# Turning the heads and the row maxima through the score ring, with ScalarE and Pool taking the results

## The diff under test

VectorE no longer takes the turned results. Pool splits the maxima into the rounded part and the rest before they are transposed (both parts in one transpose of 32 columns), and scales the heads; ScalarE copies the turned maxima and heads out of PSUM; VectorE keeps the reciprocal of the sums, read from SBUF. The turn's place is a bank of the score ring at step 4 instead of a maxima slot at step 3. Heads are turned by a product with 36 chosen columns of the identity instead of a transpose. The ScalarE task moves from step 5 to 7, VectorE's from 6 to 2, and both rings are now laid out by a list.

```diff
-        K_TURN, K_ACT, K_DVE = 3, 5, 6
+        K_TURN, K_ACT, K_DVE = 4, 7, 2
...
+        score_ring, slot_ring = [], []
+        for s in range(FIRST, LAST):
+            u, kt = s // T, s % T
+            if has_max(s):
+                slot_ring += [("max", 2 * (s + LEAD)), ("max", 2 * (s + LEAD) + 1)]
+            if kt == K_DVE and placed(D_ROW, u):
+                slot_ring.append(("task", u))
+            for j in range(J if has_scores(s) else 0):
+                score_ring.append(("score", J * s + j))
+                if j == 1 and kt == K_TURN:
+                    score_ring.append(("turn", u))
+                if j == 1 and kt == K_ACT and placed(A_ROW, u):
+                    score_ring.append(("task", u))
...
+            def split_maxima(unit):
+                pool.wait_ge(ring_free, 16 * (unit + 1))
+                pool.tensor_copy(top[:, unit % 2, :], neg_max[:, unit % 2, :]).then_inc(top_done, 1)
+                pool.wait_ge(top_done, unit + 1)
+                if unit >= 2:
+                    pool.wait_ge(maxima_turned, unit - 1)
+                pool.tensor_copy(max_parts[:, unit % 2, 0, :], top[:, unit % 2, :])
+                pool.tensor_tensor(max_parts[:, unit % 2, 1, :], neg_max[:, unit % 2, :], top[:, unit % 2, :],
+                                   ALU.subtract).then_inc(maxima_split, 1)
+
+            def divide_heads(unit):
+                heads = heads_sb[:, unit % 2, :, :, :]
+                pool.wait_ge(inv_done, unit + 1)
+                pool.tensor_tensor(ctx_all[:, unit % (2 * RU), :, :].rearrange("p t (j d) -> p t j d", j=J),
+                                   heads[:, :, :, 0:HD],
+                                   sum_inv[:, unit % 2, :, :].unsqueeze(3).to_broadcast([128, ST, J, HD]),
+                                   ALU.mult).then_inc(heads_taken, 1)
...
+                if kt == 3 and turns_maxima(u):
+                    split_maxima(u + 1)
+                if kt == 6 and turns_heads(u):
+                    divide_heads(u - 1)
...
+            def take_turned(u, src):
+                if turns_maxima(u):
+                    act.wait_ge(maxima_turned, u + 2)
+                    if u >= 1:
+                        act.wait_ge(shift_loaded, 16 * SHIFTS * u)
+                    nc.scalar.activation(shift[:, (u + 1) % 2, :], src[0:32, 256:384],
+                                         ACT.Identity).then_inc(maxima_taken, 1)
+                if turns_heads(u):
+                    if u >= 3:
+                        act.wait_ge(heads_taken, u - 2)
+                    act.wait_ge(heads_turned, u)
+                    nc.scalar.activation(heads_sb[:, (u - 1) % 2, :, :, :].rearrange("p t j c -> p (t j c)"),
+                                         src[:, 0:HEADS], ACT.Identity).then_inc(heads_copied, 1)
...
+                    if j == 1 and kt == K_TURN:
+                        take_turned(u, score_bank("turn", u))
...
                 if has_scores(s):
                     scores(s, 0)
                     scores(s, 1)
+                    if kt == K_TURN:
+                        score_bank_free("turn", u)
+                        turn(u, score_bank("turn", u))
...
-                        last = nc.tensor.transpose(TURN_SLOT[:, t * 128:(t + 1) * 128],
-                                                   pv_sb[:, (u - 1) % 2, t * 128:(t + 1) * 128], ident[:, :])
+                        last = nc.tensor.matmul(dst[:, t * J * (HD + 1):(t + 1) * J * (HD + 1)],
+                                                pv_sb[:, (u - 1) % 2, t * 128:(t + 1) * 128],
+                                                ident[:, :].rearrange("p (j c) -> p j c", j=J)[:, :, 0:HD + 1],
+                                                start=True, stop=True)
...
-            def take_turned(u):
...
+            def invert_sums(unit):
+                dve.wait_ge(heads_copied, unit + 1)
+                if unit >= 2:
+                    dve.wait_ge(heads_taken, unit - 1)
+                nc.vector.reciprocal(sum_inv[:, unit % 2, :, :], heads_sb[:, unit % 2, :, :, HD]).then_inc(inv_done, 1)
...
-                if kt == K_TURN and (turns_heads(u) or turns_maxima(u)):
-                    take_turned(u)
...
+                if kt == 5 and turns_heads(u):
+                    invert_sums(u - 1)
```

More of the change, by code:

```diff
@@ L50, in attention_mix_kernel @@
     KX = KR + 2
+    HEADS = ST * J * (HD + 1)
     Q_RUNS = [(0, 3, 0), (3, 2, 0), (5, 1, 0)]
@@ L123, in attention_mix_kernel @@
         neg_max = sb("neg_max", [128, 2, 16])
-        shift_hi = sb("shift_hi", [16, 2, 128], BF16)
-        shift_lo = sb("shift_lo", [16, 2, 128], BF16)
+        top = sb("top", [128, 2, 16], BF16)
+        max_parts = sb("max_parts", [128, 2, 2, 16])
+        shift = sb("shift", [32, 2, 128], BF16)
+        heads_sb = sb("heads_sb", [128, 2, ST, J, HD + 1])
         p_exp = sb("p_exp", [128, 2, J, HQ])
@@ L199, in attention_mix_kernel @@
         heads_taken = sem("heads_taken")
-        hi_done = sem("hi_done")
+        heads_copied = sem("heads_copied")
+        top_done = sem("top_done")
+        maxima_split = sem("maxima_split")
         inv_done = sem("inv_done")
@@ L221, in attention_mix_kernel @@
         FIRST, LAST = -LEAD, NU * T
-        END = LAST + T // 2
+        END = LAST + 1
         N_MAX = 2 * LAST
-        K_TURN, K_ACT, K_DVE = 3, 5, 6
+        K_TURN, K_ACT, K_DVE = 4, 7, 2
         def has_max(s):
@@ L239, in turns_maxima @@
             return 0 <= u + 1 < NU
[L241 to L252, removed]
         A_ROW = {0: ("x", 0), 1: ("turn", 0), 2: ("turn", 1), 3: ("x", 1), 4: ("q", 0), 5: ("q", 1), 6: ("k", 0),
@@ L272, in placed, with score_bank, max_slot @@
             return None
+        score_ring, slot_ring = [], []
[11 more added lines that the diff above has]
+                    score_ring.append(("task", u))
+        score_place = {entry: i for i, entry in enumerate(score_ring)}
+        slot_place = {entry: i for i, entry in enumerate(slot_ring)}
+        def score_bank(name, n):
+            return bank(score_place[name, n] % 3)
+        def max_slot(name, n):
+            return slot(slot_place[name, n])
         VECTOR = {(0, 0): [[("norm", 0)], []], (0, 2): [[("norm", 1)], []], (2, 0): [[("norm", 2)], []],
@@ L283, in attention_mix_kernel @@
                   (6, 4): [("tanh", 1)], (6, 6): [("exp", 0)], (6, 7): [("exp", 1)]}
-        POOL = {(0, 5): [("gather", 0)], (1, 7): [("mix", 0)], (4, 0): [("store", 0)], (5, 7): [("split", 0)],
+        POOL = {(0, 7): [("gather", 0)], (1, 7): [("mix", 0)], (4, 0): [("store", 0)], (5, 7): [("split", 0)],
                 (7, 7): [("split", 1)], (12, 0): [("memory", 0)], (12, 3): [("split", 2)], (13, 7): [("split", 3)]}
@@ L350, in place_shift @@
                 half, g = unit % 2, unit // 2
-                for c, src in enumerate((shift_hi, shift_lo)):
+                for c in range(2):
                     for h in range(2):
@@ L354, in place_shift @@
                         for p in range(2):
-                            first = (2 * h + p) * ST
+                            first = 16 * c + (2 * h + p) * ST
                             sp.dma_start(exp_q[row:row + 1, g % 2, p, half * HQ:(half + 1) * HQ],
-                                         src[first:first + ST, half, :]).then_inc(shift_loaded, 16)
+                                         shift[first:first + ST, half, :]).then_inc(shift_loaded, 16)
             place_shift(0)
@@ L459, in store_out @@
                 pool.dma_start(out[o].rearrange("(t p) d -> p t d", p=128), mixed[:, :, :]).then_inc(out_stored, 16)
+            def split_maxima(unit):
[14 more added lines that the diff above has]
+                                   ALU.mult).then_inc(heads_taken, 1)
             stage_v(0)
             first_root(slice(T, B * T), 1)
+            split_maxima(0)
             add_memory(0)
@@ L486, in _ @@
             mix(B - 1)
+            divide_heads(NU - 1)
         @block.scalar
@@ L570, in _ @@
                         empty(name, part, 0, src)
+                if s == K_TURN - T:
+                    take_turned(-1, bank(0))
             for s in range(LAST):
@@ L577, in _ @@
                     act.wait_ge(scores_ready, J * s + j + 1)
-                    nc.scalar.activation(p_exp[:, s % 2, j, :], score_bank(kt, j), ACT.Exp,
+                    nc.scalar.activation(p_exp[:, s % 2, j, :], score_bank("score", J * s + j), ACT.Exp,
                                          scale=SCALE).then_inc(exp_done, 1)
+                    if j == 1 and kt == K_TURN:
+                        take_turned(u, score_bank("turn", u))
                     if j == 1 and kt == K_ACT and placed(A_ROW, u):
@@ L582, in _ @@
                         if name == "turn":
-                            empty_turned(part, r, ACT_BANK)
+                            empty_turned(part, r, score_bank("task", u))
                         else:
-                            empty(name, part, r, ACT_BANK)
```

(88 more changed lines are left out.)

## The computation

```python
def _L0_attn_ref(x, ...):        # first: k, v shared by pairs of heads, plus a memory read
    scores = jnp.einsum('bsnd,btnd->bnst', q4, k4) * scale
    probs = jax.nn.softmax(scores, axis=-1)
    a_dot = jnp.einsum('bnst,btnd->bsnd', probs, v4)
    ...
    out = (a_dot * (1.0 - w) + a_mem * w).reshape(B, S, D_MODEL)
def _L0_ffn_ref(hidden_states, ...):   # second: q, k, v, o through _svd_moe
    attn = jax.nn.softmax(jnp.einsum('bhsd,bhtd->bhst', q, k), axis=-1)
    ctx = jnp.einsum('bhst,bhtd->bhsd', attn, v)
    ...
xn = _layernorm(x, axis=-1)
x = x + _L0_attn_ref(xn, ...) + _L0_ffn_ref(xn, ...)
```

## Baseline

| | |
|---|---|
| measured, median of 3 runs | 1529.45 us (1527.97 to 1531.69) |
| profiled execution: time, span | 1527.79 us, 1526.0 us |
| PE busy | 1372.5 us (90%) |
| DVE (VectorE) busy | 1323.6 us (87%) |
| ACT (ScalarE) busy | 1162.1 us (76%) |
| POOL (GpSimd) busy | 187.0 us (12%) |
| chain that ended last | PE 60%, DVE 29%, ACT 5%, issue 4% |
| maxima on VectorE (L999), 1024 of them | 1202.3 us busy, 109.1 us idle before them |
| exponentials on ScalarE (L578), 2048 of them | 1088.1 us busy, 283.4 us idle before them |

### Profiler output for the unedited kernel

The page is one execution under the profiler, slowest core; times in us unless marked ns, Lnnn a source line. Parts: engine busy times, 40 slices in busy tenths (PEclk is TensorE's granted clock), DMA queues, the critical chain, the costliest instruction groups (busy, mean ns, idle before and its releaser), DMA issues.

```text
span 1526.0 us, 24189 instructions
## 1 busy us (share of the span) xinstructions
PE 1372.5 (90%) x8960; PEld 365.1 (24%) x8960; DVE 1323.6 (87%) x1526; ACT 1162.1 (76%) x2219; POOL 187.0 (12%) x172
## 2 busy tenths in 40 slices
PE   2689998999999999899999999899999999999996
PEld 1222222222222222222222222222222222222222
DVE  5899899888899899888899989988898989999980
ACT  2077887787888788677888878777788887888886
POOL 3140022003200002201310002200320000000000
PEclk8599999999999999999999999999999999999999
DMA  6242122223222133122332213232122223221100
GB/s 159 52 94 50 35 64 57 49 52 68 56 46 53 32 67 74 50 45 41 66 74 53 47 42 73 33 73 53 51 65 53 41 45 66 53 50 41 37 1 15
DMA packets 61850, 83.02 MB, mean 54 GB/s; under 512 B 15012, under 2 KB 32932, under 8 KB 61732
## 3 DMA queue, kind: packets, MB, share of 16 engines
q1 hardware_dynamic: 56256, 67.68, 22.2%
q0 software_dynamic: 3792, 12.59, 2.8%
q10 hardware_dynamic: 1684, 1.20, 0.3%
HBM read 66.21 MB, written 14.68 MB: 53 GB/s over the span
## 4 chain that ended last, share of the span: by engine, by line
PE 60%; DVE 29%; ACT 5%; issue 4%; DMA 1%; ACTq 0%; SPq 0%; DVEq 0%
PE psum L744 25%; DVE neg_max L999 23%; PE psum L731 17%; PE psum L711 11%; ACT p_exp L578 4%; PE psum L756 3%; PE psum L635 2%; ACT pv_sb L552 1%; PE psum L640 1%; DVE shift_hi L1012 1%; DVE shift_lo L1022 1%; DVE ctx_all L1015 1%; DVE xn L847 1%; DVE ug L942 1%; PE psum L665 1%
## 5 line engine op out<-in xcount | busy, mean ns | idle before, releaser
L578 ACT ACTIVATE p_exp<-psum 128x512 f32<-128x512 f32 x2048 | 1088.1, 601 | 283.4 <-PE psum L731 273.4
L999 DVE TENSOR_REDUCE neg_max<-psum 128x1 f32<-128x1024 f32 x1024 | 1202.3, 1216 | 109.1 <-PE psum L711 104.0
L731 PE MATMUL psum<-exp_q,exp_k 50*128 50x512 bf16 x2048 | 611.9, 384 | 18.0 <-ACT p_exp L578 12.6
L711 PE MATMUL psum<-max_k,max_q 48*128 48x512 bf16 x2048 | 487.5, 391 | 84.9 <-DVE neg_max L999 44.0
L744 PE MATMUL psum<-p_exp,v_now 128*32 128x512 f32 x4096 | 549.9, 609 | 9.3 <-ACT pv_sb L552 5.5
L731 PEld LDWEIGHTS psum<-exp_q,exp_k 50*128 50x128 bf16 x2048 | 153.4, 94 | 617.4 <-ACT p_exp L578 568.3
L711 PEld LDWEIGHTS psum<-max_k,max_q 48*128 48x128 bf16 x2048 | 111.8, 94 | 277.5 <-DVE neg_max L999 167.6
L744 PEld LDWEIGHTS psum<-p_exp,v_now 128*32 128x32 f32 x4096 | 82.4, 108 | 170.8 <-issue 119.8
L408 POOL COPY v_now<-v_all 128x256 f32<-128x256 f32 x32 | 12.8, 401 | 564.5 <-PE psum L744 557.9
L1007 DVE RECIPROCAL sum_inv<-psum 128x16 f32<-128x16 f32 x64 | 16.5, 258 | 57.0 <-PE psum L756 57.0
L420 POOL CAST part_hi<-full 128x1024 bf16<-128x1024 f32 x14 | 14.6, 1041 | 302.9 <-ACT full L518 302.9
(11 more groups left out here) (100 smaller groups left out, 380.3 us busy)
## 6 DMA issues: line engine op xcount, KB each, us to landing
max_q<-q_parts SPq DMA_DIRECT2D x64, 192.0 KB
max_q<-q_parts SPq DMA_DIRECT2D x64, 128.0 KB
max_k<-k_parts SPq DMA_DIRECT2D x64, 96.0 KB
exp_q<-q_parts SPq DMA_DIRECT2D x64, 96.0 KB
exp_k<-k_parts SPq DMA_DIRECT2D x64, 96.0 KB
max_q<-q_parts SPq DMA_DIRECT2D x64, 64.0 KB
max_k<-k_parts SPq DMA_DIRECT2D x64, 64.0 KB
exp_q<-q_parts SPq DMA_DIRECT2D x64, 64.0 KB
```

What stands on the lines that cost most here:

```text
L578: nc.scalar.activation(p_exp[:, s % 2, j, :], score_bank(kt, j), ACT.Exp, scale=SCALE).then_inc(exp_done, 1)
L711: mm = nc.tensor.matmul(dst[:, c * HQ:(c + 1) * HQ], max_q[64 * c:64 * c + KR, mg % 2, 2 * p + h, q0:q0 + 128], max_k[64 * c:64 * c + KR, ...
L731: nc.tensor.matmul(score_bank(kt, j), exp_k[at:at + KX, g % 2, p, kt * 128:(kt + 1) * 128], exp_q[at:at + KX, g % 2, p, half * HQ:(half + ...
L999: nc.vector.tensor_reduce(neg_max[:, mu % 2, col:col + 1], slot(max_slot(s % T, h)), AX.X, ALU.max, negate=True).then_inc(ring_free, 1)
```

## A guess before measuring

Around a turn it took VectorE as the limit, TensorE just behind. Turns at 1.05 to 1.45 us against 1.11 gave minus 4 to plus 21 us over 62, plus under 1 us in the tail: 1534 us, range 1508 to 1550.

## Measured

The kernel now needs 1.0% less time.

The kernel became faster: 1514.03 us (1512.27 to 1515.42) against 1528.71 us measured beside it, a ratio of 0.990 with a 95% interval of 0.9882 to 0.9918. That is 14.7 us less, where a little more was forecast. It lies within the stated range, but the turn did not become cheaper, which was the way to a shorter time that the forecast had named.

What follows compares the result with a forecast made beforehand.

Steps and rivals of the forecast that it cites:

- the way to a shorter time that the forecast had named: At the turn: overlapping weight loads, half-cost short products and VectorE's buffers hiding half the wait give 0.7 us, about 1504 us.
- 62 turns at their change in price: Turns before the maxima run out: 1.05 to 1.45 us each against 1.11, minus 4 to plus 21 us.
- The turn's own price: Around each turn: idle VectorE plus the reciprocal, 1.05 to 1.45 us, against 1.11 us before.
- 0.9 to 1.3 us of waiting: At each turn: VectorE idles this long while TensorE does the turn between a step's second score and second maximum.
- 0.13 to 0.2 us for the reciprocal: At each turn: estimated time of the one operation left on VectorE after three of four are taken off.
- The reason given: At the turn: four float32 products, two instructions each, need eight weight loads, 0.8 to 1.2 us; four transposes took 0.66.
- VectorE is the limit: Around a turn: VectorE limits, TensorE just behind; four maxima run back to back in 4.75 us, 2.38 a step.
- The tail: At the kernel's end, where ScalarE, VectorE and Pool follow each other: under 1 us more.

## Review

### Why the prediction was wrong

**The main cause.** The change is faster because two things beside the turn save 34 us, of which the turn takes back 19. Moving the task places alone gave 13.3 us (1516.18 against 1529.48), and laying out the rings without needless gaps 19.5 us (1509.94); both together made 1495.17 us. The whole change, which adds the new turn, took 1514.03 us. The forecast was 1534 us, a little slower, within 1508 to 1550. That the time lies inside is luck: the lower part of the range stood for a turn that costs 0.7 us of VectorE's time, and it cost 1.44.

**The prediction priced the turn and nothing else.** Its sum was 62 turns at their change in price; for the moves of the task places it put down nothing, without a reason, and did not look at what a place is next to. In the kernel before, VectorE's gate scaling and the first expert weights ran while Pool split the next row's k; they took 1.48 and 2.43 us instead of 0.23 and 0.48, TensorE ran out of work for 1.7 us and then had a granted clock of 0.50 for over 5 us. That unit took some 28.1 us, and some 23.4 us without the collision, three times, once for each batch row that is prepared during another. Moving Pool's split alone, with all else as before, took 13.3 us off (1516.16 us), and the clock stayed at 1.00. The two operations were 3.2 us longer (1.25 and 1.95); the remaining 1.5 us of the unit's 4.7 are put down to the stretch with the lower clock. No run held the clock up alone, so this split between the two is an estimate and not isolated.

**It put down nothing for the rings either.** The sum set the new turn against the old one and overlooked that the old rings left out a bank and a slot in every unit, task or not. Those gaps stood in the trace as idle times of VectorE of 0.52 and 0.49 us in units without any task, and both were gone when the gaps alone were taken out. That saved about 0.75 us in such a unit, 0.25 us in a unit with a ScalarE task, and nothing where both tasks are placed.

**The turn's own price came out at the upper end.** The forecast was that a turn would cost 1.05 to 1.45 us of VectorE's time, where the old one cost 1.11: minus 4 to plus 21 us in all. (Its terms, 0.9 to 1.3 us of waiting and 0.13 to 0.2 us for the reciprocal, make 1.03 to 1.50.) In the turn that was read it cost 1.44 us, 0.16 of them the reciprocal, and the change is slower by 0.27 us in each ordinary unit than the same kernel with the old turn, and by 19 us in all (1514.03 against 1495.17). Of the 22.2 us between the two profiled executions, 13.4 lie in units 1 to 61, 2.4 ahead of them and 6.4 behind them. The reason given holds too: four float32 products are eight instructions, each with its weight load, and take 1.08 us where four transposes took 0.66, so that the maxima go on 1.12 us after the turn's start instead of 0.69. The loads appear to set that pace, though no run isolates them: eight took 0.97 us in a turn of the changed kernel. The Trainium skill, page "TensorE: Matmul & The Clock Gate", section "LDWEIGHTS (loading the stationary operand)", puts a load at its number of columns over 1.2 GHz, which for 128 columns is 107 ns and for eight 0.85 us by estimate; the trace's 0.97 us is a little above that.

**"VectorE is the limit" was too simple.** That is what the prediction said of the time around a turn. Relieving VectorE of three small operations a unit brought nothing on balance, since the turn holds the maxima on TensorE up 0.43 us longer and VectorE then waits for TensorE. VectorE's share of the chain fell from 29% to 7%, TensorE's rose from 60% to 78%.

**The tail was mis-sized, mostly by the clock.** Under 1 us was allowed for it. In the profiled executions the stretch behind the last copy of the accumulators took 13.1 us in the change and 9.4 us in the kernel with the old turn, and the last two units 2.7 us more. In the change the granted clock was 0.50 from 1498.6 to 1508.9 us, in the other kernel 1.00 to the end, and the same eight transposes took 1.97 and 1.06 us. Followed step by step, about 2.6 of the tail's 3.7 us are TensorE's work at the lower clock, and about 1 us is the longer turn and the engines that follow each other (an estimate, with 1.08 us for the turn's products at the upper clock). Those of the change, then those of the other kernel:

```profile
1504.76 1.97 PE L737 MATMUL psum<-ident,elu_t 128*128 128x128 f32 x8 [1.66 <-ACT elu_t L657]
...
1484.48 1.06 PE L686 MATMUL psum<-ident,elu_t 128*128 128x128 f32 x8 [1.21 <-ACT elu_t L606]
```

Whether the clock falls there in each execution of the change is not shown.

### What to carry to other kernels

Before pricing a moved piece of work, look at what runs beside it at its old place and at its new one: an operation many times as long as its twins elsewhere, ending just when another engine's ends, is the sign of a collision, which can cost more than the work itself. When an engine idles in a unit where nothing is placed, read how the ring of buffers counts its places; a gap kept for a task that is not there can cost time too (here up to 0.75 us a unit). A rewrite that bundles such savings with its own idea can be faster although the idea costs time, so try the pieces one by one.

### What the runs showed of the hardware

A VectorE operation on four columns, 0.23 us alone, took 1.48 us beside Pool's 2.1 us operation, but the maxima, which read PSUM, kept their pace beside the same Pool work: four in 4.75 us from 261.86 in the kernel after, while Pool split from 260.45 to 267.99. The change made one such collision of its own: at the start Pool adds the memory read later, and four expert weights took 3.42 us instead of 0.85; what that cost in all is not shown.

```profile
66.17 2.34 POOL L452 TENSOR_TENSOR elu_e<-elu_e,ob_row 128x1024 f32<-128x1024 f32 x1
68.59 2.39 POOL L456 TENSOR_TENSOR x_all<-x_all,elu_e 128x1024 f32<-128x1024 f32 x1
...
67.85 3.42 DVE L1018 TENSOR_SCALAR ug<-u_sb,gs 128x128 f32<-128x128 f32 x4
```
